# First stage and attention in one program block, with the experts' first-layer weights split during attention

## The edit

- Both stages share one block. What attention needs of a tile's queries and keys is moved into helpers (`features`), and tile 0's features, and the norms of tile 1, are computed in the last steps of the first stage (`EARLY = 2`).
- The loads and the split of `fc1_w` and `fc1_b` leave the first stage (`first_hi`, `first_lo` are gone). The loads are issued behind those of `fc2_w`, the last two experts' in attention; attention splits half an expert per tile. The small copy of the biases goes to its end.
- In the first stage TensorE forms the segment rows one step ahead, three small operations of the norm go from GpSimd to VectorE, and the second power of GpSimd goes behind the gathers. Scratch moves into the still empty upper half of `W1`.
- In attention VectorE writes the values (`vaug`) ahead of the features (`fpad`), and adds to the state of the same step's tile ahead of its wait for the turned output, where it was at the head of the next step. The clearing of `vaug` goes to GpSimd.

```diff
             for e in range(E - 2):          # loads: fc2_w alone
-                sp.dma_start(raw1(e, 0), v.fc1_w[e][0:P]).then_inc(sem, 16)
...
+            first.bias_loads(sp)
+            for e in range(E - 2):
+                if e == E // 2 - 2:
+                    sp.wait_ge(s.gates_ok, 1)
+                first.loads(sp, e, (first.sems.ld_w1, first.sems.ld_w1b)[e >= E // 2 - 2])
...
# GpSimd, first stage
+            pool.memset(key.fpad[:], 0.0).then_inc(key.sems.a_pad, 1)
...
                     gather(c + 2, c % 2)
                 diagonals(c + 2)
+                second_norm(c)
+            for n in range(EARLY):
+                key.norms(pool, n)
...
# ScalarE, first stage
-                first_hi(n - 1)
...
+                if n == STEPS - 3:
+                    key.squares(act, 0)
+                if n == STEPS - 1:
+                    key.powers(act, 0)
+                    key.squares(act, 1)
...
# TensorE, first stage
+                if n == STEPS - 3:
+                    key.project(pe, 0)
+                for i in (0, 1) if n == 0 else ():
+                    segments(i)
...
+                if 1 <= n < NG - 1:
+                    segments(n + 1)
                 bias_sums(n)
...
+                if n == STEPS - 1:
+                    key.project(pe, 1)
...
# VectorE, first stage
+                    dve.tensor_tensor(r2[:], rs[:], rs[:], ALU.mult).then_inc(s.r2_ok, 1)
+                    dve.tensor_tensor(m2[:], r2[:], mv[:, :, 1], ALU.mult).then_inc(s.m2_ok, 1)
+                    dve.tensor_scalar(m2e[:], m2[:], 1e-6, None, ALU.add).then_inc(s.m2e_ok, 1)
-                first_lo(n - 1)
+                if n == STEPS - 3:
+                    key.sums(dve, 0)
+                if n == STEPS - 2:
+                    key.normed(dve, 0)
+                    key.turned(dve, 0, 0)
             product_of(0)
+            key.padded(dve, 0, 0)
             phase_of(1)
+            key.sums(dve, 1)
...
# attention: its own block is gone
-        block = ctx.enter_context(nc.Block())
+            pool.wait_ge(ready.h, ready.all_h)
+            pool.memset(vaug[:], 0.0).then_inc(s.a_zero, 1)
...
# ScalarE, attention, tile(3)
                     act.activation(osq[:], on[:], ACT.Square, accum_out=oss[:]).then_inc(s.a_osq, 1)
+                    first.high(act, n)
...
# VectorE, attention
-                if tile(3):
-                    dve.wait_ge(s.a_past, done(n))
-                    dve.tensor_tensor(kept, kept, stmp[:].rearrange("p (h d) -> p h d", d=DV), ALU.add)
...
                     dve.tensor_tensor(vaug[:, b, :, 0:DH], ...)
+                if tile(1):
+                    if n >= 1:
+                        key.padded(dve, n, b % 2)
                 if tile(0):
                     dve.scalar_tensor_tensor(og[:, b], og[:, b], 1.0, VO[:, D:2 * D], ALU.add, ALU.mult)
+                if tile(2):
+                    dve.wait_ge(s.a_past, done(n))
+                    dve.tensor_tensor(kept, kept, stmp[:].rearrange("p (h d) -> p h d", d=DV), ALU.add)
+                if tile(3):
+                    first.low(dve, tile(3)[0])
                 if tile(2):
                     dve.wait_ge(s.a_outT, done(n))
...
+    def high(act, h):                       # half h of the 32 halves: expert h // 2, part h % 2
+        e, c = h // 2, h % 2
+        wait_loaded(act, e)
+        if h >= 4:
+            act.wait_ge(s.w1_lo, h - 3)
+        act.activation(v["W1"][:, e, 2 * c, :], raw(e, c), ACT.Copy, scale=WS).then_inc(s.w1_hi, 1)
+    def low(dve, h):
+        dve.wait_ge(s.w1_hi, h + 1)
+        dve.scalar_tensor_tensor(v["W1"][r, e, 2 * c + 1, :], raw(e, c)[r], WS, v["W1"][r, e, 2 * c, :],
+                                 ALU.mult, ALU.subtract).then_inc(s.w1_lo, 1)
```

More of the change, by code:

```diff
@@ L210, in program @@
             wproj = sbuf(att, "wproj", [HD, 2, 2, D], F16)
+            key = features(nc, sbuf, sems, bank, att, locals())
+            first = first_weights(nc, sems, locals())
+            block = att.enter_context(nc.Block())
             with ExitStack() as emb:
+                pos = sbuf(emb, "pos", [P, NG, D])
+                segw = sbuf(emb, "segw", [NB * NSEG, NB, D])
+                hotT = sbuf(emb, "hotT", [NB * NSEG, NG * P])
+                seg_hot = sbuf(emb, "seg_hot", [P, NG, NB, NSEG])
+                tok_id = sbuf(emb, "tok_id", [P, NG, NB], I32)
                 params = sbuf(emb, "params", [P, NT, 4 * H])
@@ L236, in halves, with features, project, squares @@
     return w.rearrange("(k d) n -> d k n", k=2)
+EARLY = 2
+def features(nc, sbuf, sems, bank, ctx, v):
+    v = named("Shared", v)
+    NQ, hf = 2 * H, DH // 2
+    QK = bank[0]
+    ssum = sbuf(ctx, "ssum", [P, NQ])
+    ms = sbuf(ctx, "ms", [P, NQ])
+    rn = sbuf(ctx, "rn", [P, NQ])
+    qn = sbuf(ctx, "qn", [P, 2, H, DH])
+    t1 = sbuf(ctx, "t1", [P, 2, H, DH])
+    rot = sbuf(ctx, "rot", [P, NQ, DH])
+    ex = sbuf(ctx, "aex", [P, NQ * DH])
+    sq = sbuf(ctx, "asq", [P, NQ * DH])
+    minus1 = sbuf(ctx, "minus1", [P, 1])
+    fpad = sbuf(ctx, "fpad", [P, 2, NQ, 2 * DH])
+    s = sems("a_pad", "a_qk", "a_sq", "a_sum", "a_ms", "a_rn", "a_qn", "a_t1", "a_t2", "a_rot", "a_exp", "a_fp",
+             "a_supd")
+    def project(pe, n):
+        pe.wait_ge(s.a_qn, done(n) - 1)
+        for j, (a, c) in enumerate(PAIRS):
+            mm = pe.matmul(QK[:, 0:2 * D], v.latT[:, a, bass.ds(n * P, P)], v.wlat[:, c, 0:2 * D],
+                           start=(j == 0), stop=(j == 2))
+        mm.then_inc(s.a_qk, 1)
+    def squares(act, n):
+        act.wait_ge(s.a_qk, done(n))
+        act.wait_ge(s.a_sum, done(n) - 1)
+        act.activation(sq[:], QK[:, 0:2 * D], ACT.Square).then_inc(s.a_sq, 1)
+    def sums(dve, n):
+        dve.wait_ge(s.a_sq, done(n))
+        dve.wait_ge(s.a_ms, done(n) - 1)
+        dve.tensor_reduce(ssum[:], sq[:].rearrange("p (h d) -> p h d", d=DH), AX.X, ALU.add).then_inc(s.a_sum, 1)
+    def norms(pool, n):
+        wait_alone(pool, s.a_sum, done(n))
+        pool.tensor_scalar(ms[:], ssum[:], 1.0 / DH, 1e-6 * WS * WS, ALU.mult, ALU.add).then_inc(s.a_ms, 1)
+        pool.wait_ge(s.a_ms, done(n))
+        pool.wait_ge(s.a_qn, done(n) - 1)
+        pool.tensor_tensor(rn[:], ms[:], v.neghalf[:, 0:NQ], ALU.pow).then_inc(s.a_rn, 1)
+    def normed(dve, n):
+        dve.wait_ge(s.a_rn, done(n))
+        qk = QK[:, 0:2 * D].rearrange("p (h d) -> p h d", d=DH)
+        dve.tensor_tensor(qn[:].rearrange("p a h d -> p (a h) d"), qk,
+                          rn[:].rearrange("p (h u) -> p h u", u=1).broadcast_to([P, NQ, DH]),
+                          ALU.mult).then_inc(s.a_qn, 1)
+    def turned(dve, n, i):
+        dve.wait_ge(s.a_qn, done(n))
+        def table(k):
+            return v.rope[:, k, :, bass.ds(i, 1), :].broadcast_to([P, 2, H, DH])
+        dve.tensor_tensor(t1[:], qn[:], table(0), ALU.mult).then_inc(s.a_t1, 1)
+        dve.tensor_tensor(qn[:], qn[:], table(1), ALU.mult).then_inc(s.a_t2, 1)
+        dve.wait_ge(s.a_t1, done(n))
+        dve.wait_ge(s.a_t2, done(n))
+        a = t1[:].rearrange("p a h d -> p (a h) d")
+        c = qn[:].rearrange("p a h d -> p (a h) d")
+        dve.scalar_tensor_tensor(rot[:, :, 0:hf], a[:, :, 0:hf], 1.0, c[:, :, hf:],
+                                 ALU.add, ALU.add).then_inc(s.a_rot, 1)
+        dve.scalar_tensor_tensor(rot[:, :, hf:], a[:, :, hf:], 1.0, c[:, :, 0:hf],
+                                 ALU.add, ALU.add).then_inc(s.a_rot, 1)
+    def powers(act, n):
+        act.wait_ge(s.a_fp, done(n) - 1)
+        act.wait_ge(s.a_rot, done(n, 2, 1))
+        act.activation(ex[:], rot[:].rearrange("p h d -> p (h d)"), ACT.Exp, bias=minus1[:, 0:1]).then_inc(s.a_exp, 1)
+    def padded(dve, n, slot):
+        dve.wait_ge(s.a_rot, done(n, 2, 1))
+        dve.wait_ge(s.a_exp, done(n))
+        if n >= 2:
+            dve.wait_ge(s.a_supd, done(n) - 2)
+        dve.scalar_tensor_tensor(fpad[:, slot, :, 0:DH], ex[:].rearrange("p (h d) -> p h d", d=DH), 1.0,
+                                 rot[:], ALU.min, ALU.max).then_inc(s.a_fp, 1)
+    own = dict(pe=(s.a_qk,), act=(s.a_sq, s.a_exp), pool=(s.a_ms, s.a_rn),
+               dve=(s.a_sum, s.a_qn, s.a_t1, s.a_t2, s.a_rot, s.a_fp))
+    return named("Features", dict(sems=s, own=own, fpad=fpad, minus1=minus1, project=project, squares=squares, sums=sums,
+                                  norms=norms, normed=normed, turned=turned, powers=powers, padded=padded))
@@ new lines, in first_weights, with stage, raw, loads @@
+def first_weights(nc, sems, v):
+    s = sems("ld_w1", "ld_w1b", "ld_w1_14", "ld_w1_15", "w1_hi", "w1_lo", "ld_b1", "b1_hi", "b1_lo", "b1_put")
+    HALVES = 2 * E
+    def stage(c, first):
+        return v["latT"][0:P, c, first * G * P:first * G * P + 2 * FH].bitcast(F32)
+    def raw(e, c):
+        if e >= E - 2:
+            return stage(c, 2 * (e - (E - 2)))
+        return v["W1"][:, e + 2, 2 * c:2 * c + 2].rearrange("d a n -> d (a n)").bitcast(F32)
+    bias_at = slice(96, 96 + E)
```

(166 more changed lines are left out.)

115 lines of the change are left out of this document (25 added, 90 removed).

## The program it belongs to

```python
h = segments_embed + pos[None, :, :] + tokens_embed
x_norm = rmsnorm(layernorm(h), ln_w)
latent = silu(x_norm @ w_comp)
q, k, v = split(latent @ w_qkv)                 # 12 heads of 16
q, k = rope(rmsnorm(q, qn_w)), rope(rmsnorm(k, kn_w))
q_f, k_f = elu(q) + 1, elu(k) + 1
gate = clip(sigmoid(amp * amp * cos(phase - phase) * temperature) * 1.2 - 0.1, 0.05, 0.95)
kv_states = cumsum(k_f v_f * gate * dt / decay) * decay
out = (q_f . kv_states) / (q_f . z_states)
attn_out = rmsnorm(out, memn_w) @ w_proj * silu(latent @ w_outgate)
# later, per expert e:
h_e = gelu(xf @ fc1_w[e] + fc1_b[e])
y_e = layernorm(h_e) @ fc2_w[e] + fc2_b[e]
```

## Baseline

| | before |
|---|---|
| median of three runs | 1018.42 us |
| the profiled execution / its span | 1016.75 us / 1014.8 us |
| 80 to 110 us (first stage), busy | VectorE 29.32 us, TensorE 24.18 us, ScalarE 24.81 us |
| 110 to 129 us (end of the stage), busy | VectorE 12.34 us, TensorE 6.57 us |
| 129 to 146 us (start of attention), busy; granted clock | VectorE 6.42 us, TensorE 5.96 us, GpSimd 11.55 us; 0.50 |
| 146 to 400 us (attention), busy of 254 us | TensorE 225.94, VectorE 212.17, GpSimd 184.83, ScalarE 111.84 us |
| one tile of attention, from one `stmp` on VectorE to the next | 8.80 us (307.34 to 316.14 us) |

### Profiler output for the unedited kernel

The page is one execution under the profiler, slowest core; times in us unless marked ns, Lnnn a source line. Parts: engine busy times, 40 slices in busy tenths (PEclk is TensorE's granted clock), DMA queues, the critical chain, the costliest instruction groups (busy, mean ns, idle before and its releaser), DMA issues. The chain is left out here.

```text
span 1014.8 us, 25383 instructions
## 1 busy us (share of the span) xinstructions
PE 820.1 (81%) x7323; PEld 585.3 (58%) x7323; DVE 741.5 (73%) x2381; ACT 585.6 (58%) x1327; POOL 682.9 (67%) x928
## 2 busy tenths in 40 slices
PE   2998448888888988749889883689999999999762
PEld 1565337777777777625655552556666666666541
DVE  4599748888888888635788776677876776777872
ACT  2487724444444444356656643377777777777881
POOL 6688057777777777420477767547788777777795
PEclk9999859999999999959999995799999999999995
DMA  8971000000000000010122325445454555541772
GB/s 149 274 190 32 2 1 2 1 2 2 2 2 1 3 2 2 1 48 22 64 104 89 125 110 150 153 90 107 109 104 113 118 115 115 115 96 41 215 215 69
DMA packets 130969, 80.09 MB, mean 79 GB/s; under 512 B 87386, under 2 KB 124854, under 8 KB 130838
## 3 DMA queue, kind: packets, MB, share of 16 engines
q1 hardware_dynamic: 118490, 51.84, 20.9%
q0 software_dynamic: 11488, 26.56, 9.3%
q10 hardware_dynamic: 860, 0.08, 0.1%
HBM read 26.92 MB, written 32.83 MB: 59 GB/s over the span
## 5 line engine op out<-in xcount | busy, mean ns | idle before, releaser
L2095 PE MATMUL bank<-W,hT 128*128 (+1 forms) x1278 | 134.9, 251 | 27.6 <-ACT hT L2147 11.0
L2095 PEld LDWEIGHTS bank<-W,hT 128*128 128x128 f16 x1278 | 100.1, 99 | 75.4 <-issue 37.4
L2347 DVE BATCH_NORM_STATS2 est<-h 128x6 f32<-128x384 f32 x142 | 79.3, 558 | 79.4 <-ACT h L2139 77.4
L2004 POOL DMA_INDIRECT y_tok<-y,dest_i x110 | 119.6, 1087 | 23.3 <-issue 20.6
L977 POOL TENSOR_TENSOR rn<-ms,neghalf 128x24 f32<-128x24 f32 x32 | 133.4, 4168 | 2.7
L2082 PE MATMUL bank<-W,exT 128*128 (+1 forms) x590 | 120.4, 336 | 7.1 <-issue 4.0
L1315 POOL DMA_INDIRECT x_rows<-xp,slot_i x96 | 96.3, 1003 | 33.9 <-issue 26.4
L2139 ACT ACTIVATE h<-bank 128x384 f32<-128x384 f32 x142 | 69.5, 489 | 48.8 <-PE bank L2082 47.4
L2000 POOL TENSOR_TENSOR ers<-eva,neghalf 128x1 f32<-128x1 f32 x142 | 83.3, 586 | 11.9 <-POOL eva L1992 0.2
L2147 ACT ACTIVATE hT<-bank 128x384 f16<-128x384 f16 x142 | 69.5, 489 | 37.3 <-PE bank L2115 32.4
L1496 PE MATMUL bank<-xnT,w 96*128 96x512 f16 x384 | 87.9, 388 | 2.0 <-ACT xnT L1469 2.0
(11 more groups left out here) (322 smaller groups left out, 1971.4 us busy)
## 6 DMA issues: line engine op xcount, KB each, us to landing
x1buf<-y_tok SPq DMA_DIRECT2D x32, 288.0 KB, 3.8
x_rows<-xp SPq DMA_DIRECT2D x8, 512.0 KB, 2.9
W<-in_L_ffn_fc_w SPq DMA_DIRECT2D x14, 288.0 KB, 6.0
out<-hbuf SPq DMA_DIRECT2D x32, 96.0 KB, 2.2
W<-in_L_ffn_fc_w SPq DMA_DIRECT2D x14, 192.0 KB, 5.3
W<-in_L_ffn_fc_w SPq DMA_DIRECT2D x28, 96.0 KB, 5.5
x_rows<-zero SPq DMA_DIRECT2D x16, 128.0 KB
exT<-x_rows SPq DMA_TRANSPOSE x118
```

The costliest lines, as they stand in the source:

```text
L2004: pool.indirect_dma_start(v.y_tok, bass.IndirectOffsetOnAxis(ap=dest_i[:, k:k + 1], axis=0), y[:, k % 4, :], None).then_inc(e_out[k % 4], 16)
L2095: mm = pe.matmul(YP[m][:, 0:D], hT[:, m, a, c * P:(c + 1) * P], w[:, b, c, :], start=(j == 0 and c == 0), stop=(j == 2 and c == FK - 1))
L2347: dve.bn_stats(st[:, m, :], h[:, m, :]).then_inc(s.e_st, 1)
```

## Timing with the edit

The kernel now needs 0.51% more time.

The changed kernel takes 1023.59 us (median of six, 1020.66 to 1025.4) against 1018.78 us before (median of six on the same chip): ratio 1.0051, 95% interval 1.003 to 1.0072. It is slower by half a per cent. The forecast was 999 us, between 989 and 1009.

A forecast was written before the change was run, and what follows sets the result against it. It took VectorE as nearly full in the first stage's later steps, and a chain over VectorE, TensorE and ScalarE as attention's period. 1018.4 - 5 - 5 - 10 + 1 = 999.4, say 999 us, between 989 and 1009.

The forecast's parts named there:

- The segment rows one step earlier take 5 us off.: First stage's start: half the bytes ahead of the sums and segment rows one step earlier save 5 us.
- The later steps give 0.7 us each.: First stage, later steps: VectorE loses 2.09 us of work a step; 0.7 us allowed in each of 7, 5 us.
- The norm: First stage, later steps: VectorE gets three small operations back; no separate size, within the 0.7 us allowed a step.
- Tile 0's features,: Before attention: about 5 us ahead of tile 1's features, mostly to go into idle engines ahead of the last gate.
- The turn from stage to attention gives 10 us: From last gate into attention: waits and tile 0's features move mostly into idle engines ahead of the gate; 10 us off.
- The brake that was named: Turn to attention: GpSimd clears its buffers only behind the second early power, holding the values back some 6 us.
- Attention keeps its period: Attention, 32 tiles of 8.80 us: gaps take the low half and the state; 0 us change.
- The late copy of the biases may show 1 us: Late copy of the biases: may add 1 us.
- The strongest way to slower: Attention: gaps don't take low halves, 16.6 us return; turn gives only 5 us; 1026 us. Chance of slower 0.05.

## Afterwards

### Why the prediction was wrong

The main cause of the slower kernel is where the change put TensorE's segment rows in the first stage: one step ahead, but in front of the weight sums and the latent's matmul, with a wait for VectorE's rows of the same step. With those rows put back at the head of the step and all else as changed, the kernel took 1010.04 us instead of 1023.59; with them still a step ahead but behind the latent's matmul, 1006.14 us. Alone in the kernel before they made it 1027.55 us against 1018.35.

- **"The segment rows one step earlier take 5 us off."** The benefit was seen and the price was not; this is the step that failed. VectorE's wait of 9.19 us for these rows did go, and the second group was added 5.9 us earlier (27.71 instead of 33.57 us). But an engine's stream is in order. The rows of the next group wait for this group's addition on VectorE, so the sums and the latent behind them wait too, and VectorE's last operation of the step needs that latent. VectorE's head of a step, TensorE's three parts and ScalarE's two became one ring of 12.80 us (89.64 to 102.44 us), and the mean step 13.57 us, where the stage had run at 10.13 us a step. The prediction named TensorE as "close behind" by its busy time and did not follow what the moved instruction waits for, nor what stands behind it.
- **"The later steps give 0.7 us each."** Seven steps were to gain from the 2.09 us of VectorE's work on the first-layer weights that leave each of them. With the first ring cut, the step is 9.88 us against 10.13, so the term was three times too large, about 3 us in all. VectorE was the limit before: between 80 and 110 us it was busy 29.32 of 30 us, and no wait of it for another engine shows between 50 and 100 us. But the same change put three small operations of the norm on VectorE and the second power behind GpSimd's gathers, and with the rows behind the latent's matmul the next ring runs over just these: VectorE's norm, GpSimd's power, ScalarE's scaling and latent, and back to VectorE, 9.39 us in one turn and 10.3 us in the next. ScalarE starts to scale a group's rows 2.9 to 4.2 us after VectorE began to write them; in the kernel before it was 0.5 to 1.4 us. This is read from the traces; a kernel with the rows behind the latent's matmul and the norm as before was not run.
- **The clock.** TensorE idled 2.0 us in each turn of the ring, and its granted clock fell again and again to 0.50, the lower level (1.2 GHz), in the first stage; the mean between 34 and 80 us was 0.81 where it had been 1.00. At that level the weight sums took up to 3.93 us instead of 2.12 us, inside the ring. With the rows at the head of the step the clock was 1.00 from 34 to 110 us, so the fall followed the waits. How the ring's cost divides between wait and clock was not tried. An estimate from rows of the changed kernel: TensorE's three parts take 7.2 us of the turn of 12.80 us and 8.7 us of the turn of 14.35 us before it, and about 5.5 us at a clock of 1.00 (1.55, 2.12 and 1.98 us, which overlap a little). So at full clock the ring would take about 11.2 us. Of the 3.7 us between 13.57 and 9.88 us, some 1.3 us would be the ring itself and 2.4 us the clock. The Trainium skill, "TensorE: Matmul & The Clock Gate", section "Part 1: The HAM clock gate", says that the share of clock pulses let through is set by how busy the engine has been of late; the trace agrees, as the granted clock went back to 1.00 with the wait gone.
- **The norm.** Moving three small operations to VectorE and the second power behind GpSimd's gathers was priced as free. With the norm as before, the changed kernel took 1019.53 us, 4 us less, though the two intervals of the ratio to the kernel before overlap a little (0.9986 to 1.0039 and 1.003 to 1.0072). In the tail, where a group has nothing to hide behind, its power is on the way: from the last group's rows to the last gate 34.0 us instead of 36.7 us.
- **Tile 0's features,** which were to go mostly into idle engines ahead of the last gate, were priced at nothing there too. The stretch from the last group's rows to the last gate took 31.3 us in the kernel before; in the 2.7 us left to 34.0 lie tile 0's features on VectorE (2.4 us from 128.66 to 131.07 us) and five table loads of ScalarE of 1.28 us each between 131 and 140 us, where the kernel before shows none between 60 us and attention. The Trainium skill, "ScalarE: Activation LUTs", section "What ACT_TABLE_LOAD costs", gives about 1283 ns for the load itself, which these rows bear out. Behind these loads VectorE waits 0.64 us for the sine and 1.22 us for the tanh. This share of the tail was only read from the traces, not tried. Together the tail grew by 5.4 us, so that even with the segment rows behind the latent's matmul, where the last group was added 7.9 us earlier than before (87.90 instead of 95.83 us), the last gate came just 2.6 us earlier (124.59 instead of 127.15 us) and not the 10 us that were forecast.
- **"The turn from stage to attention gives 10 us": right behind the last gate.** From there to the first tile's `stmp` (VectorE's first operation on a tile's part of the state) it is 9.5 us instead of 19.8, 10.4 us less; 2.7 us of it came back ahead of the gate, as just told. The brake that was named is there too: VectorE waits 4.59 us for GpSimd's clearing behind its second early power.
- **"Attention keeps its period": right.** In its midst a tile takes 8.77 us instead of 8.80, with a low half of 0.55 us in every tile; from the first to the last `stmp` it is 276.5 us instead of 276.0. Taking the state out from before `stmp` lengthened the wait for TensorE there from 0.17 to 0.45 us and gave nothing, as TensorE's sums end last at that place. With VectorE's values ordered ahead of the features, the 0.40 us wait for the tanh is gone, which makes room for the low half.
- **"The late copy of the biases may show 1 us": 2.4 us show, but their cause is open.** From the last `stmp` to the next stage the changed kernel takes 18.95 us instead of 16.55. The kernel before with the segment rows alone, which has no late copy, takes 16.54 us. The trace speaks against the copy: its two transfers are issued from 438.66 us on and land 2.0 us after their issue, before GpSimd's last operation of the block ends at 442.45 us. The time is lost behind that operation: 4.8 us from there to the next stage, where it was 2.1 us.
- **The strongest way to slower** was given as low halves that the gaps don't take, at 1026 us. The time came near it, but by another way: the loss lies in the first stage.

### What to carry to other kernels

When an instruction is moved ahead in an in-order stream, its own input is only half the question: write down what it waits for and everything that stands behind it, and see whether that wait's producer needs any of it in the next turn. A lead is safe behind the instruction that closes the ring, as here behind the latent's matmul (1006.14 us), and harmful in front of it (1023.59 us). An engine without a gap is the limit, but relieving it pays only down to the next ring: look for that ring, and for what the same change adds to it. Here 2.09 us less work in a step gave 0.25 us.

### What was not expected of the hardware

In the changed kernel waits of 2.0 us, one in each turn of 13 us, came with falls of TensorE's granted clock to 0.50 in stretches of the first stage, while with the segment rows at the head of the step it kept 1.00 for 76 us (34 to 110 us). Such a wait alone doesn't do it: in the kernel before TensorE stood idle 2.06 us ahead of its operation at 101.39 us, and the clock stayed at 1.00 until 115 us. What decides was not tried. And ScalarE's exponential in the midst of the gate's tanh and sine brought five loads of tables of 1.28 us each, at 131.15, 133.46, 135.25, 136.93 and 138.48 us, while the kernel before, with tanh and sine alone there, shows none in that place.
